# Input rows in a buffer of their own, loads over two stages, phase tables inside later stages

## The edit

The input is padded to 768 tokens a sequence. The first stage no longer reads its tokens from the windows: the rows are loaded as 96 partitions of 8 consecutive tokens, and 16 transposes of 94 rows to a pair put them into `XT`, whose column is 8 times the partition plus the token in the run. The first block issues a small pack (identity and masks), the first-stage weights, the rows, the phases and the windows of two tiles; the block of the token products issues the windows of the other four tiles, the shared weights, the weights of the sequences and the mixture weights. The windows are waited for at the weighing. The high part of the mixture weights is made on ScalarE in the block of the weighing, the phases are reduced on VectorE between the evictions of the first pair's causal product, and the low part and the sines are made at the end of the block of the first mixture's `norm`. The memset of `C1` moves there too.

```diff
+ROWS, ROWED, RUN = 94, 96, 8
+assert ROWS * RUN == LIN
...
-PARTS = ("shared", "begin", "sequences", "heads", "own", "late")
+PARTS = ("first", "begin", "phases", "shared", "sequences", "heads", "own", "late")
...
-    part_of = lambda k: ("late" if k in LATE else "begin" if first(k, "tok_", "a0_v", "a0_o", "phases") else
+    part_of = lambda k: ("late" if k in LATE else "first" if k in ("ident", "two_eyes", "later", "half_pi") else "phases" if k == "phases" else
+                         "begin" if first(k, "tok_", "a0_v", "a0_o") else
                          "sequences" if first(k, "a0_", "m0_", "h1_") else "heads" if k in ("f1_heads", "f1_gate") else
...
-    def load_windows(self, sp, b):
+    def load_rows(self, sp, b):
+
+        x = self.dram["x"]
+        src = bass.AP(x.tensor, x.offset + self.seqs * b * ROWED * RUN * D, [[RUN * D, ROWED], [ROWED * RUN * D, self.seqs], [1, RUN * D]])
+        sp.dma_start(self.XR[:, :, :], src).then_inc(self.rows_here[b], 16)
+
+    def load_windows(self, sp, b, tiles=range(NT)):
 
         x = self.dram["x"]
         windows = self.X9.rearrange("p (q t) c -> p q t c", t=NT)
-        for t in range(NT):
-            src = bass.AP(x.tensor, x.offset + t * P * D, [[LIN * D, NSEQ], [D, P], [1, WIN * D]])
+        for t in tiles:
+            src = bass.AP(x.tensor, x.offset + t * P * D, [[ROWED * RUN * D, NSEQ], [D, P], [1, WIN * D]])
             rows = src[self.seqs * b:self.seqs * (b + 1)].rearrange("o p c -> p o c")
             for a, e in SPRAYED:
-                sp.dma_start(windows[a:e, :, t, :], rows[a:e]).then_inc(self.windows, 16)
-
-    def wait_windows(self, engine):
-
-        engine.wait_ge(self.windows, 16 * NT * len(SPRAYED))
-
-    def window_pool(self):
+                sp.dma_start(windows[a:e, :, t, :], rows[a:e]).then_inc(self.windows[b], 16)
+
+    def wait_windows(self, engine, b):
+
+        engine.wait_ge(self.windows[b], 16 * NT * len(SPRAYED))
+
+    def turn_rows(self, block, b):
+
+        s = self.s
+        XT = self.XT.rearrange("p (q c j) -> p q j c", q=self.seqs, j=RUN)
+        halves = [(0, 5), (5, RUN)]
+
+        @block.tensor
+        def _(pe):
+            pe.wait_ge(self.rows_here[b], 16)
+            for q in range(self.seqs):
+                for h, (a, e) in enumerate(halves):
+                    for j in range(a, e):
+                        out = self.bank(2 * q + h)[0:D, ROWS * (j - a):ROWS * (j - a) + ROWS]
+                        last = pe.transpose(out, self.XR[0:ROWS, q, D * j:D * j + D], self.w("ident")[0:ROWS, 0:ROWS])
+                    last.then_inc(s["turned"], 1)
+
+        @block.scalar
+        def _(act):
+            for q in range(self.seqs):
+                a, e = halves[0]
+                act.wait_ge(s["turned"], 2 * q + 1)
+                act.activation(XT[0:D, q, a:e, :], self.bank(2 * q)[0:D, 0:ROWS * (e - a)].rearrange("p (j c) -> p j c", c=ROWS), ACT.Copy)\
+                   .then_inc(s["copied_a"], 1)
+
+        @block.vector
+        def _(dve):
+            for q in range(self.seqs):
+                a, e = halves[1]
+                dve.wait_ge(s["turned"], 2 * q + 2)
+                dve.tensor_copy(XT[0:D, q, a:e, :], self.bank(2 * q + 1)[0:D, 0:ROWS * (e - a)].rearrange("p (j c) -> p j c", c=ROWS))\
+                   .then_inc(s["copied_d"], 1)
+
+    def window_pool(self, b):
 
         s, X9, SC = self.s, self.X9, self.ST2[:, 0:self.nt * WIN]
         seqs = range(self.seqs)
         seq = lambda a: a.rearrange("p (q l) -> p q l", l=LIN)
         XT, QT, KT = seq(self.XT), seq(self.QT), seq(self.KT)
         hk = LIN // 2
...
+        if b:
+            with self.block() as block:
+                self.turn_rows(block, b)
...
+            if b == 0:
+                self.load_rest(block)
...
+                self.wait_windows(dve, b)
...
+                self.high_weights(block)
...
-                  loads=(lambda sp: self.load_windows(sp, b + 1), None) if self.seqs * (b + 1) < NSEQ else None,
+                  loads=(lambda sp: (self.load_rows(sp, b + 1), self.load_windows(sp, b + 1)), None) if self.seqs * (b + 1) < NSEQ else None,
...
-        self.causal_product(self.V, True, out)
+        self.causal_product(self.V, True, out, self.reduce_phases() if b == 0 else ())
...
+                  behind=self.low_weights_and_sines if b == 0 else None)
...
+    def load_rest(self, block):
+
+        @block.sync
+        def _(sp):
+            self.load_windows(sp, 0, range(2, NT))
+            for part in ("shared", "sequences"):
+                self.load(sp, part, self.arrived)
+            sp.dma_start(self.mixture_weights, self.dram["mixture"]).then_inc(self.arrived, 16)
+
+    def high_weights(self, block):
+
+        s = self.s
+
+        @block.scalar
+        def _(act):
+            act.wait_ge(self.arrived, 16 * 3)
+            act.activation(self.MW[:, 0, :], self.mixture_weights, ACT.Copy).then_inc(s["first_part"], 1)
+            act.activation(self.MB[:, 0], self.wx("m0_b2"), ACT.Copy).then_inc(s["first_part"], 1)
...
+    def reduce_phases(self):
+
+
+
+        ph, k, r = self.w("phases"), self.C1[0:128, 0:L], self.TRIG
...
+        def first(dve, link):
+            dve.wait_ge(self.begun, 16)
+            link(dve.tensor_scalar(r, ph, 0.15915494309189535, None, ALU.mult))
+        return (first,
+                lambda dve, link: (link(dve.tensor_scalar(r, r, round_up, None, ALU.add)), link(dve.tensor_scalar(k, r, -round_up, None, ALU.add))),
+                lambda dve, link: link(dve.scalar_tensor_tensor(r, k, -parts[0], ph, ALU.mult, ALU.add)),
+                lambda dve, link: link(dve.scalar_tensor_tensor(r, k, -parts[1], r, ALU.mult, ALU.add)),
+                lambda dve, link: (link(dve.scalar_tensor_tensor(r, k, -parts[2], r, ALU.mult, ALU.add)),
+                                   link(dve.tensor_scalar(r, r, PI_DOWN, -PI_DOWN, ALU.min, ALU.max))))
+
+    def low_weights_and_sines(self, block):
+
+        s, r = self.s, self.TRIG
+
+        @block.vector
+        def _(dve):
+            dve.scalar_tensor_tensor(self.MW[:, 1, :], self.MW[:, 0, :], -1.0, self.mixture_weights, ALU.mult, ALU.add).then_inc(s["mask_ready"], 1)
+            dve.tensor_tensor(self.MB[:, 1], self.wx("m0_b2"), self.MB[:, 0], ALU.subtract).then_inc(s["mask_ready"], 1)
+
+        @block.gpsimd
+        def _(pool):
+            pool.memset(self.C1[D:128, :], 1.0).then_inc(s["step_pool"], 1)
+
+        @block.scalar
+        def _(act):
+            self.tables(act, ACT.Sin)
+            act.activation(r[0:D, :], r[0:D, :], ACT.Abs).then_inc(s["phase_ready"], 1)
+            act.activation(r[D:128, :], r[D:128, :], ACT.Sin).then_inc(s["phase_ready"], 1)
+            act.wait_ge(s["phase_ready"], 1)
+            act.activation(r[0:D, :], r[0:D, :], ACT.Sin, bias=self.w("half_pi")[0:D, :], scale=-1.0).then_inc(s["phase_ready"], 1)
...
-            t.load(sp, "shared", s["loaded"])
+            t.load(sp, "first", t.opened)
             t.load(sp, "begin", s["loaded"])
-            t.load_windows(sp, 0)
-            sp.dma_start(mixture, dram["mixture"]).then_inc(t.begun, 16)
-            t.load(sp, "sequences", t.arrived)
+            t.load_rows(sp, 0)
+            t.load(sp, "phases", t.begun)
+            t.load_windows(sp, 0, range(2))
 
         @block.gpsimd
         def _(pool):
             link = t.chain(pool, s["step_pool"])
-            for rows in (t.XT[D:128, :], t.C1[D:128, :], t.C2[D:128, :], t.G1, t.ONES):
+            for rows in (t.XT[D:128, :], t.C2[D:128, :], t.G1, t.ONES):
                 link(pool.memset(rows, 1.0))
             link(pool.memset(t.RES, 0.0))
             link(pool.memset(t.VO[D:128, :], 0.0))
...
 
         @block.vector
         def _(dve):
-            dve.wait_ge(s["loaded"], 32)
+            dve.memset(t.still[:, :], 0.0).then_inc(s["step_dve"], 1)
+            dve.wait_ge(t.opened, 16)
             dve.tensor_copy(t.identb[:, :], t.w("ident")[0:P, 0:P]).then_inc(s["step_dve"], 1)
             dve.tensor_copy(t.laterb[:, :], t.w("later")).then_inc(s["step_dve"], 1)
-            dve.memset(t.still[:, :], 0.0).then_inc(s["step_dve"], 1)
-            dve.tensor_copy(t.EYES[:, :, :], t.w("two_eyes")[:, 0:E0 + 1].unsqueeze(2).broadcast_to((128, E0 + 1, 128))).then_inc(s["step_dve"], 1)
             dve.wait_ge(s["prod_ready"], 1)
-            dve.tensor_copy(t.VO[0:D, :], t.bank(0)[0:D, 0:D]).then_inc(s["step_dve"], 1)
+            dve.tensor_copy(t.VO[0:D, :], t.bank(4)[0:D, 0:D]).then_inc(s["step_dve"], 1)
 
         @block.tensor
         def _(pe):
-            pe.wait_ge(s["loaded"], 32)
-            pe.matmul(t.bank(0)[0:D, 0:D], t.w("a0_v"), t.w("a0_o"), start=True, stop=True).then_inc(s["prod_ready"], 1)
-
-    t.phase_tables(mixture)
+            pe.wait_ge(t.opened, 16)
+            pe.wait_ge(s["step_dve"], 2)
+            t.keep(pe, 1.7)
+            pe.wait_ge(s["loaded"], 16)
```

(48 more changed lines are left out.)

## The computation

```python
x = ...                                          # (4, 750, 64)
# pooling over windows of 9 tokens: WIN = 9, 742 tokens remain
# score of window row r = v . tanh(W_qry x[t + 4] + W_key x[t + r] + b); h[t] = sum_r softmax_r(score) * x[t + r]
# then: relu attention, a mixture of 8 experts and a shared one (Wr, W1p, b1p, W2p, b2p), and a memory layer with
cos_p = jnp.cos(phases)                          # phases = base_phases[:Lc]: input weights, no activation in them
sin_p = jnp.sin(phases)
mem_real = jnp.cumsum(value * cos_p, axis=1)
mem_imag = jnp.cumsum(value * sin_p, axis=1)
```

## The kernel as it stood

| | before |
|---|---|
| median of 3 runs | 1841.64 us (1840.35 to 1843.96) |
| the profiled execution | 1852.43 us |
| its span, slowest core (of 1825.3 to 1850.9 us) | 1850.9 us |
| PE, DVE, ACT, POOL busy | 87%, 59%, 41%, 6% |
| PE busy from 0 to 12.40 us, from 12.40 to 35.70 us | 0.44 us, 6.12 us |
| PE busy from 38.20 to 57.00 us, from 57.00 to 75.00 us | 16.04 us, 17.52 us |
| loads from 0 to 45 us | 7.01 MB |

### Its profile

How to read it: one execution, slowest core, us unless ns; L and a number is a source line. 1 busy time by engine, 2 the same in 40 slices (tenths; PEclk the granted TensorE clock), 3 DMA queues, 4 the chain that set the end, 5 groups by cost and what they waited for, 6 DMA issues and landing times. The chain is left out here.

```text
span 1850.9 us, 32452 instructions; the slowest of 8 cores (1825.3 to 1850.9 us)
## 1 busy us (share of the span) xinstructions
PE 1605.3 (87%) x8876; PEld 1138.0 (61%) x8876; DVE 1091.0 (59%) x3545; ACT 757.1 (41%) x1494; POOL 108.2 (6%) x352
## 2 busy tenths in 40 slices
PE   3999998889997699988379989998998999778888
PEld 2676677567677555566256656665665666666655
DVE  3745535745545554434778858967875885444544
ACT  2315542325541154433146546645654564233232
POOL 1110000110000000000101001100100110000200
PEclk9778989999999897899689999999998999999998
DMA  5300000000000400000010031031003003100000
GB/s 151 75 1 1 1 1 1 1 2 1 1 1 14 164 1 2 1 1 1 1 34 2 1 115 28 1 109 34 1 28 103 13 1 109 53 22 12 1 1 3
DMA packets 14741, 50.70 MB, mean 27 GB/s; under 512 B 2632, under 2 KB 7496, under 8 KB 12776
## 3 DMA queue, kind: packets, MB, share of 16 engines
q1 hardware_dynamic: 14568, 48.63, 8.8%
HBM read 42.34 MB, written 0.10 MB: 23 GB/s over the span
## 5 line engine op out<-in xcount | busy, mean ns | idle before, releaser
L2278 PE MATMUL psum<-hidden,tables 128*128 128x372 f32 x1024 | 405.9, 480 | 2.1 <-DVE hidden L2318 2.0
L409 PE MATMUL psum<-nothing_bf,ident_bf 124*124 124x248 bf16 x2477 | 320.1, 290 | 93.9 <-PEq L394 74.2
L409 PEld LDWEIGHTS psum<-nothing_bf,ident_bf 124*124 124x124 bf16 x2477 | 293.9, 148 | 113.3 <-issue 111.0
L2288 ACT ACTIVATE hidden<-psum 128x372 f32<-128x372 f32 x512 | 245.8, 482 | 172.4 <-PE psum L2262 154.1
L2262 PE MATMUL psum<-score_parts,pair_of_keys 128*128 128x372 f32 x512 | 309.7, 609 | 0.0
L2318 DVE SCALAR_TENSOR_TENSOR hidden<-psum,hidden 128x372 f32<-128x372 f32 x512 | 270.3, 540 | 63.0 <-ACT hidden L2288 57.7
L2278 PEld LDWEIGHTS psum<-hidden,tables 128*128 128x128 f32 x1024 | 184.0, 191 | 67.5 <-issue 9.1
L2262 PEld LDWEIGHTS psum<-score_parts,pair_of_keys 128*128 128x128 f32 x512 | 97.3, 190 | 60.2 <-issue 1.3
L403 ACT ACT_TABLE_LOAD x47 | 60.3, 1283 | 123.9 <-PEq L394 123.8
L1707 DVE TENSOR_TENSOR expert_hidden<-expert_hidden,psum 128x372 f32<-128x372 f32 x144 | 72.1, 542 | 57.1 <-ACT expert_hidden L1693 56.7
L1693 ACT ACTIVATE expert_hidden<-psum,weights_sequences 128x372 f32<-128x372 f32 x144 | 73.8, 571 | 50.8 <-PE psum L1637 50.6
(11 more groups left out here) (513 smaller groups left out, 2469.6 us busy)
## 6 DMA issues: line engine op xcount, KB each, us to landing
tables<-in_tables SPq DMA_DIRECT2D x10, 2048.0 KB, 15.0
windows<-in_x SPq DMA_DIRECT2D x12, 504.0 KB
score_parts<-score_parts SPq DMA_DIRECT2D x64, 93.0 KB, 2.2
key_head_weights<-in_head_weights SPq DMA_DIRECT2D x10, 288.0 KB, 15.7
layer_weights<-in_layers SPq DMA_DIRECT2D x5, 480.0 KB, 4.1
tables<-in_pack_late SPq DMA_DIRECT2D x1, 1872.0 KB, 7.6
weights_own<-in_pack_own SPq DMA_DIRECT2D x1, 1692.0 KB, 9.9
probs_t_of_part<-in_mixture SPq DMA_DIRECT2D x1, 1152.0 KB, 17.1
```

What stands on the lines that cost most here:

```text
L409: pe.matmul(self.bank(bank)[0:P, 0:2 * P], self.identb[:, :], self.still[:, :], start=True, stop=True)
L2278: pe.matmul(KV(u), self.TABLES[u // 2][:, 128 * c:128 * c + 128], PK(m), start=(c == 0), stop=(c == NC - 1)).then_inc(s["pv_ready"], 1)
L2288: act.activation(E(n), Z(n), ACT.Exp).then_inc(s["exp_ready"], 1)
```

## Forecast, written ahead of the run

The prediction took the kernel's first 38 us to be bound by waiting for loads, with TensorE almost idle. Its terms summed to -25.8 + 5.3 = -20.5 us, or 1821 us, range 1812 to 1831 us.

## On the chip

Change in run time: -1.6%.

| | before | changed |
|---|---|---|
| median time of the runs taken together | 1842.8 us | 1815.05 us (1809.66 to 1816.92, 4 runs) |
| ratio | 1 | 0.9844, 95% interval 0.9809 to 0.9879 |
| span of a core, median over cores and runs | 1830.9 us (15 runs, made beside the experiments) | 1808.0 us (4 runs) |
| mean span of the slowest core | 1841.6 us | 1812.6 us |

The kernel is faster by 1.6%: 27.75 us on the slowest core, 22.9 us on the median core. Executions in which the cores of one die ran at a lower clock are left out of the two span rows and of the times of the experiments. The profiled execution took 1814.92 us, its slowest core 1813.4 us.

What follows compares the result with a forecast made beforehand.

Steps and rivals of the forecast that it cites:

- Start, -25.8 us: Kernel start: token products need only small pack, first-stage weights and rows, so begin at about 12.5 us, 25.8 us earlier.
- Sines and low weights at the end of a norm, +4 us: Norm of the first mixture: appended low mixture weights and sines need about 3.9 us of ScalarE alone, +4 us.
- Phase steps in the causal product, +1 us: First causal product: VectorE phase steps fit between evictions, except the last, which stands before a copy, +1 us.
- Strided copies of the second pair, up to +0.5 us: Second pair: its strided copies cost up to 0.5 us.
- The rival, a granted clock of 0.65 because TensorE loses its idle start: First stages: clock falls from 0.80 to 0.65, lengthening some 127 us by 29 us, to about 1850 us; slower: 0.04.

Runs made afterwards that it cites:

- rows alone: Changed kernel with the phase block, mixture-weight split and old load order back ahead of the token products, rows in their own buffer: 1844.8 us, ratio to before 1.0026.
- the phase block alone: Changed kernel with rows turned from the windows again, all windows issued in the first block, phases and mixture-weight split left in later stages: 1846.14 and 1836.43 us.

## Looking back

### Why the prediction was right, and where it missed

The prediction said 1821 us and faster; measured were 1815.05 us, in its range (1812 to 1831). Its main step is the cause of the outcome: the first token products no longer wait for all windows and the mixture weights, and start 25.8 us earlier (38.27 to 12.48 us on the slowest cores of the two traces). When a chain of memsets held the start back to 38.5 us and nothing else was changed, the kernel took 1842.0 and 1839.35 us, as much as before the change. Beside it one smaller term was sized wrong, one came out at its size for another reason, and two were not seen.

- **Start, -25.8 us.** Right. That it fits to 0.1 us is luck of the two cores compared: over the eight cores the products began between 37.8 and 39.9 us before and between 11.7 and 14.0 us after, and the median core gained 25.5 us. The rows landed at 8.1 us (said: about 8), and the weighing and the mixture weights waited for no load. Both halves of the change are needed for the whole of it: with the phase block put back at the start the products began at 38.8 us and the gain was gone (ratio to before 1.0026); with the rows taken from the windows again, and the phases left in the later stages, they began at 25.4 us.
- **Sines and low weights at the end of a norm, +4 us.** The size came out on the median core (from the norm's start to the routing 15.60 us became 19.55), but not for the stated reason. The sum was made of ScalarE's work alone. On three cores that work ended 17.7 us after the norm's start and VectorE's low weights ended last, at 18.05 us; there the price was 2.8 us (18.38). On the other five the last twelve products of the router took 2.62 us instead of 1.44, with the granted clock at half, and the stretch took 19.56 us. Leaving the work out brought the stretch to 16.42 us. Filling the tail with TensorE products that nothing reads did not settle what the clock costs: the stretch behind the tail became 0.8 us shorter, but the filling made the tail 0.6 us longer, and the stage stayed at 99.3 us (99.4 without).
- **Phase steps in the causal product, +1 us.** Mis-sized: 2.4 us (19.64 to 22.04, and 19.42 without the steps). The step counted only the last steps in front of one copy, and TensorE did wait 1.10 us for that copy. Earlier steps delay evictions as well: on core 4 VectorE ended a phase step at 78.94 us and only then took scores that TensorE had ready at 78.61. The clock adds to it: the one core with a granted clock of 1.00 in this stretch took 21.23 us, six with 0.92 took 22.0 to 22.4, one with 0.86 took 23.72; before, six of eight cores had 1.00, and without the steps all eight.
- **Strided copies of the second pair, up to +0.5 us (0.3 in the sum).** Right: from the first transpose to the first token product of the second pair 2.55 us became 2.83 (medians of the cores). On four of the eight cores the products behind them also took longer up to the first sum, 7.4 to 7.5 us instead of 5.88. The forecast had no term for that.
- **The token products themselves.** Missing from the sum: +2.7 us. Before, 37 unused products and 14 transposes stood right ahead of them, and the four token products took 1.50 us. Now TensorE has done 3.3 us of such products early, then the transposes, and waits 2.27 us for the end of the block; the four take 2.56 us. With the phase block (and its unused products) back, the stretch to the first sum is 5.88 us again instead of 8.58. The Trainium skill says of TensorE ("TensorE: Matmul & The Clock Gate", "What's actually happening") that "the default state is throttled, and activity releases the throttle"; the trace agrees, with 2.56 and 1.50 us for the same work. No run puts the unused products back alone, so that they are what was lost is argued, not shown; with the rows taken from the windows again, two of eight cores had 5.88 us with only the transposes right ahead.
- **The product keys.** Missing too, and the largest miss: -7.2 to -7.6 us on even cores and -4.0 to -4.2 us on odd ones, with no edit in that stage. The kernel before pauses VectorE for 0.24 us ahead of one reciprocal there; TensorE, idle for 1.65 us some 5 us earlier (as in the changed kernel), then waits 1.70 us instead of 1.36, and its granted clock falls to half (1.2 of 2.4 GHz). The changed kernel has six VectorE instructions fewer ahead of that place, and the pause falls where VectorE is still busy with a product and is not seen. Six idle memsets put the pause back, the clock fell on all eight cores, and the kernel took 1822.71 us, 7.7 us more than the changed kernel.
- **The rival, a granted clock of 0.65 because TensorE loses its idle start.** It did not come. It started from 0.80 in one window of one core; six of the eight cores of that execution had no such loss, and the same stretch after the change had 0.94 on the slowest core. The early stages did lose some clock (1.00 to 0.92 in the causal product, 0.98 to 0.95 in the mixture stage), but not for the lost idle start: with the start held back to 38.5 us both stayed, and without the moved work the causal product had 1.00. The clock of a single core is no base for a forecast; the view of all cores is.

In sum, -25.5 us at the start, +9.05 in the token products (2.70), the causal product (2.40) and the norm's end (3.95), about +1 us in the stretches between them, and -5.7 in the product keys (medians of the cores, cores 2 and 3 of before included) make -21 us, against 22.9 us on the median core. That this lies so near the forecast of -20.5 us is in part luck: some 5 us of costs that were not foreseen (token products, causal product, between) are cancelled by the 5.7 us of the product keys, which no step of the prediction contains. The slowest core gained 5 to 6 us more than the median one: before, it lay 10.7 us above the median core, now 4.6 us. Whether this is the change or the small number of runs after it (four) is open.

### What to carry to other kernels

Ask of the first product what it really needs, and load that first: a start that waits for data of later stages costs its whole wait, and where two such waits stand in a row, taking away the one that ends first pays nothing while the other stands (rows alone: 38.8 us instead of 39.1; the phase block alone: 25.4 us; both: 13.7 us). Work that moves into later stages is paid where it stands in the order of an engine's program, in every gap that it overfills, not only in the last. Before crediting a change with all of a difference, look for stages that it does not touch: a few instructions more or less on an engine can move a pause onto or off a chain hundreds of microseconds later.

### What the runs showed of the hardware

- VectorE pauses at a fixed step of its instruction stream. In the trace before the change, pauses of about 0.35 us stood at the 4155th, 4283rd, 4411th, 4539th and 4667th of its recorded instructions (waits for semaphores counted), 128 apart; the one at the reciprocal is at the 5051st, seven times 128 after the first. At each of these six places a packet of 8 KiB starts 1.1 to 1.3 us later on queue 14, which the profile calls an instruction queue (core 4). In three kernels (before the change, with six idle memsets at the start of VectorE's program, with the rows taken from the windows) that pause lay on the chain to TensorE there, and with the phase block put back at the start one instruction on; in these four the product keys took 582.2 to 583.6 us, in the changed kernel and the three other variants 576.5 to 576.7 (medians of the cores). The Trainium skill says of instruction loading ("Runtime: NRT & Kernel Launch", "Instruction fetch mechanics") that "The cost of crossing a 16 KiB boundary is one DMA tail-bump, mostly hidden." Here the step is 128 instructions and a packet 8 KiB, and one pause was not hidden: it cost 0.34 us directly and, with the clock that fell behind it, 4.0 to 7.6 us in all.
- Behind the same pause the clock fell for 13.7 us on the even cores and 6.8 us on the odd ones of the kernel before, and for 13.7 us on all eight cores with the six memsets. Why they differ was not tried.
- The record of the granted clock can miss a slow stretch: with the start held back to 38.5 us, the windows view of 38 to 47 us gives 1.00 on the slowest core, while the first eight token products took 5.3 us and the next eight 2.8.
